# Two blocks of a shared expert computed behind the routed tiles, between the sums of the results

## What was changed

Blocks 2 and 3 of the shared expert leave `share_schedule`; only their transposes and splits (`st`) stay in front of the routed tiles. `tail_schedule` computes their six units behind the last routed tile, with seven of the sixteen result sums between them. Their down products go into banks 4 to 7, and the result sums of the same blocks are added into the same banks, so that their `sh_sum` falls away. The order of the blocks in the last stage becomes 2, 3, 0, 1; gate and up use banks 0 to 3 there, and other SBUF buffers.

```diff
+N_HOLD = 2
+SHARED_FIRST = N_BLK - N_HOLD
+TAIL = tuple(range(2, N_BLK)) + (0, 1)
...
+            tsg = [xte[:, i] for i in range(2)]
+            tta = [v[:].rearrange("p t k e -> p (t k e)") for v in (eqk, tmp)]
...
+        def gate_bank(q, n):
+            return 2 * (n % 2) + (2 if q < SHARED_FIRST else 0)
...
             half_sum(1)
-            for b in range(N_BLK):
-                half_sum(b * TT + 3)
-                if b < LAST:
-                    half_sum(b * TT + 5)
+            for i, b in enumerate(TAIL):
+                half_sum(i * TT + 3)
+                if i < LAST:
+                    half_sum(i * TT + 5)
                 ln_pow(("f", b))
...
             expert_act(1)
-            for b in range(N_BLK):
+            tail_schedule(gu=sh_act)
+            for b in TAIL:
...
             expert_dve(1)
-            for b in range(N_BLK):
-                dve.wait_ge(f_mm, TT * (b + 1))
+            tail_schedule(gu=sh_prod)
+            for i, b in enumerate(TAIL):
+                dve.wait_ge(f_mm, TT * (i + 1))
+                if b >= SHARED_FIRST:
+                    dve.wait_ge(s_dn, N_SH * (b + 1))
                 link(nc.vector.tensor_tensor(xb(b), tok_sum(2 * b), xb(b), ALU.add))
...
             def sh_down(q, i):
                 n = N_SH * q + i
                 pe.wait_ge(s_al, n + 1)
-                if i == 0:
+                if i == 0 and q < SHARED_FIRST:
                     pe.wait_ge(att_dn, N_BLK)
                     if q:
                         pe.wait_ge(s_ev, q)
+                if i == 0 and q == SHARED_FIRST:
+                    pe.wait_ge(y_ev, sum(TILES))
                 for t in range(TT):
                     tok = slice(t * P, (t + 1) * P)
-                    mm = product(ps[:, t // 2, tok_out(t)], [((sah[n % 2][:, tok], sal[n % 2][:, tok]), pair(shh[:, i], shl[:, i], 2 * D, D))],
+                    bank = (2 * q if q >= SHARED_FIRST else 0) + t // 2
+                    mm = product(ps[:, bank, tok_out(t)], [((sah[n % 2][:, tok], sal[n % 2][:, tok]), pair(shh[:, i], shl[:, i], 2 * D, D))],
                                  first=i == 0 and t % 2 == 0, last=i == N_SH - 1)
...
-            pe.wait_ge(s_ev, N_BLK)
+            pe.wait_ge(s_ev, SHARED_FIRST)
             pe.wait_ge(tab, 2)
             expert_pe(1)
 
-            def result_sum(t):
+            def result_sum(p):
+                t = tail_tile(p)
                 at, loads = result(1, t)
                 pe.wait_ge(pl_in[at], 16 * loads)
...
+                fresh = t // TT < SHARED_FIRST and t % 2 == 0
                 for k in range(n):
-                    mm = nc.tensor.matmul(ps[:, t // 2, tok_out(t)], ident[:], res[at][:, k], start=k == 0 and t % 2 == 0,
+                    mm = nc.tensor.matmul(ps[:, t // 2, tok_out(t)], ident[:], res[at][:, k], start=fresh and k == 0,
...
-            pe.wait_ge(y_ev, sum(TILES))
-            for t in range(NT):
-                result_sum(t)
+            tail_schedule(gu=sh_up, dn=sh_down, sums=result_sum)
...
-    for q in range(1, N_BLK):
+    for q in range(1, SHARED_FIRST):
...
+    for q in range(SHARED_FIRST + 1, N_BLK):
+        do(st, q, 0)
+        do(st, q, 1)
+
+
+def tail_schedule(gu=None, dn=None, sums=None):
...
+    units = [(q, i) for q in range(SHARED_FIRST, N_BLK) for i in range(N_SH)]
+    p = 0
+    for n, unit in enumerate(units):
+        do(gu, *unit)
+        if n:
+            do(dn, *units[n - 1])
+        for _ in range(min(n - 1, 2)):
+            do(sums, p)
+            p += 1
+    do(dn, *units[-1])
+    for p in range(p, NT):
+        do(sums, p)
```

More of the change, by code:

```diff
@@ L372, in build_program @@
             norms += [("a", b - 1)] * (b > 0) + [("e", b + 1)] * (b < LAST)
-        norms += [("a", LAST)] + [("f", b) for b in range(N_BLK)]
+        norms += [("a", LAST)] + [("f", b) for b in TAIL]
         n_rank = {n: i for i, n in enumerate(norms)}
@@ L389, in result, with tail_tile @@
                 return (t, 1) if t < TT else (t % 2, t // 2)
-            i = t % N_RES
-            return i, t // N_RES + 1 + (NT // 2 - 1 if i < 2 else 1 if i < TT else 0)
+            p = TAIL.index(t // TT) * TT + t % TT
+            i = p % N_RES
+            return i, p // N_RES + 1 + (NT // 2 - 1 if i < 2 else 1 if i < TT else 0)
+        def tail_tile(p):
+            return TAIL[p // TT] * TT + p % TT
         def combined(eng, layer, b):
@@ L429, in w_o_t, with share_g, share_a @@
             return pair(atth, attl, o_o + h * D, D)
+        def gate_bank(q, n):
+            return 2 * (n % 2) + (2 if q < SHARED_FIRST else 0)
+        def share_g(q):
+            return sgs if q < SHARED_FIRST else tsg
+        def share_a(q):
+            return ta if q < SHARED_FIRST else tta
         def v_part(v, i):
@@ L516, in results @@
                         sp.wait_ge(cb_dn[t % 2], t // 2)
-                    if layer == 1 and t >= N_RES:
-                        sp.wait_ge(f_mm, t - N_RES + 1)
+                    if layer == 1 and TAIL.index(b) * TT + t % TT >= N_RES:
+                        sp.wait_ge(f_mm, TAIL.index(b) * TT + t % TT - N_RES + 1)
                     sp.dma_start(res[i].bitcast(U32), y_of[:, t]).then_inc(pl_in[i], 16)
@@ L668, in _, with half_sum @@
             expert_rows(1)
-            def half_sum(t):
-                at, loads = result(1, t)
+            def half_sum(p):
+                at, loads = result(1, tail_tile(p))
                 pool.wait_ge(pl_in[at], 16 * loads)
@@ L890, in sh_act @@
                     act.wait_ge(s_t, n - 1)
-                nc.scalar.activation(sgs[n % 2], ps[:, 2 + 2 * (n % 2)], ACT.Silu).then_inc(s_sg, 1)
+                nc.scalar.activation(share_g(q)[n % 2], ps[:, gate_bank(q, n)], ACT.Silu).then_inc(s_sg, 1)
                 act.wait_ge(s_t, n + 1)
@@ L894, in sh_act @@
                     act.wait_ge(s_dn, n - 1)
-                nc.scalar.copy(sah[n % 2], ta[n % 2]).then_inc(s_ah, 1)
+                nc.scalar.copy(sah[n % 2], share_a(q)[n % 2]).then_inc(s_ah, 1)
             share_schedule(tl=lambda c: xt_out(2 * N_BLK - 1, c), route_act=lambda: routing_act(2 * N_BLK - 1),
@@ L1348, in sh_prod @@
                     dve.wait_ge(s_al, n - 1)
-                nc.vector.tensor_tensor(ta[n % 2], sgs[n % 2], ps[:, 3 + 2 * (n % 2)], ALU.mult).then_inc(s_t, 1)
+                nc.vector.tensor_tensor(share_a(q)[n % 2], share_g(q)[n % 2], ps[:, gate_bank(q, n) + 1], ALU.mult).then_inc(s_t, 1)
                 dve.wait_ge(s_ah, n + 1)
-                nc.vector.tensor_tensor(sal[n % 2], ta[n % 2], f32(sah[n % 2]), ALU.subtract).then_inc(s_al, 1)
+                nc.vector.tensor_tensor(sal[n % 2], share_a(q)[n % 2], f32(sah[n % 2]), ALU.subtract).then_inc(s_al, 1)
             def sh_sum(q):
@@ L1715, in sh_up @@
                     pe.wait_ge(t_lo, N_BLK * HEADS * 2)
-                for bank, o, done in ((2 + 2 * (n % 2), 0, s_g), (3 + 2 * (n % 2), D, s_u)):
+                for bank, o, done in ((gate_bank(q, n), 0, s_g), (gate_bank(q, n) + 1, D, s_u)):
                     product(ps[:, bank], [((shh[:, i, o + c * P:o + (c + 1) * P], shl[:, i, o + c * P:o + (c + 1) * P]),
@@ L1741, in _ @@
                            prefix=lambda: prefix(1), rows=lambda: rows(1), st=sh_t, gu=sh_up, dn=sh_down)
-            pe.wait_ge(s_ev, N_BLK)
+            pe.wait_ge(s_ev, SHARED_FIRST)
             pe.wait_ge(tab, 2)
             expert_pe(1)
-            def result_sum(t):
+            def result_sum(p):
+                t = tail_tile(p)
                 at, loads = result(1, t)
                 pe.wait_ge(pl_in[at], 16 * loads)
-                if t % 2:
-                    pe.wait_ge(cb_y[1], NT + t // 2 + 1)
-                n = 2 if t % 2 else TOP_K
+                if p % 2:
+                    pe.wait_ge(cb_y[1], NT + p // 2 + 1)
+                if p == 0:
+                    pe.wait_ge(y_ev, sum(TILES))
+                n = 2 if p % 2 else TOP_K
+                fresh = t // TT < SHARED_FIRST and t % 2 == 0
                 for k in range(n):
-                    mm = nc.tensor.matmul(ps[:, t // 2, tok_out(t)], ident[:], res[at][:, k], start=k == 0 and t % 2 == 0,
+                    mm = nc.tensor.matmul(ps[:, t // 2, tok_out(t)], ident[:], res[at][:, k], start=fresh and k == 0,
                                           stop=k == n - 1, skip_group_check=True)
                 mm.then_inc(f_mm, 1)
-            pe.wait_ge(y_ev, sum(TILES))
-            for t in range(NT):
-                result_sum(t)
+            tail_schedule(gu=sh_up, dn=sh_down, sums=result_sum)
 def mix_schedule(prep=None, scale1=None, t1=None, split=None, proj=None, conv=None, prod=None, out=None, x1=None, x1f=None,
@@ L1919, in share_schedule, with do @@
         do(ev, q)
+    for q in range(SHARED_FIRST + 1, N_BLK):
+        do(st, q, 0)
+        do(st, q, 1)
+def tail_schedule(gu=None, dn=None, sums=None):
+    def do(step, *a):
+        if step:
+            step(*a)
```

(2 more changed lines are left out.)

## What the kernel has to compute

```python
def _L1_ffn_ref(x, gate_weight, gate_up_weights, down_weights, shared_gate_up, shared_down):
    scores = softmax(x @ gate_weight.T)                 # 16 experts
    topk_weight, topk_idx = top_k(scores, 4)
    y = zeros_like(x)
    for e in range(16):
        w_e = sum(where(topk_idx == e, topk_weight, 0), axis=-1)
        y = y + w_e[:, None] * _glu_ffn(x, gate_up_weights[e], down_weights[e])   # hidden 176
    y = y + _glu_ffn(x, shared_gate_up, shared_down)    # shared expert, hidden 352
    return y                                            # then layernorm(x + y)
# _glu_ffn: silu(x @ gate.T) * (x @ up.T) @ down.T
```

## The kernel as it stood

| what | value |
|---|---|
| median of three runs | 1514.06 us |
| profiled execution, its own time | 1514.95 us |
| its span in the trace | 1513.0 us |
| PE busy | 1295.0 us (86%) |
| DVE busy | 905.7 us (60%) |
| ACT busy | 633.3 us (42%) |
| POOL busy | 611.5 us (40%) |
| share of PE in the chain that ended last | 66% |

### Profiler output for the unedited kernel

One profiled execution on the slowest core, in us unless ns is written; L12 is line 12 of the kernel. 1 busy time (PEld: TensorE's weight loads), 2 busy tenths in 40 slices (PEclk: granted clock), 3 DMA queues, 4 the chain that ended last, 5 costly groups with the idle time before them and its releaser, 6 DMA issues.

```text
span 1513.0 us, 22959 instructions
## 1 busy us (share of the span) xinstructions
PE 1295.0 (86%) x7292; PEld 1038.8 (69%) x7292; DVE 905.7 (60%) x2570; ACT 633.3 (42%) x1609; POOL 611.5 (40%) x586
## 2 busy tenths in 40 slices
PE   4697887259999899389999899999997799999976
PEld 3586786136556556288999899888896576666655
DVE  3556755525445455478788888788786544444436
ACT  5434421024434334165656565555564233333320
POOL 0322425657666666500011103422314415777743
PEclk9798988579999999599999999999999899999998
DMA  3100001379989998400000100100001137999967
GB/s 109 60 1 1 30 30 59 108 274 355 369 314 353 329 340 296 148 1 1 1 15 15 39 1 29 59 12 26 34 11 50 67 121 248 330 334 329 324 223 236
DMA packets 75238, 215.08 MB, mean 142 GB/s; under 512 B 13936, under 2 KB 35056, under 8 KB 75120
## 3 DMA queue, kind: packets, MB, share of 16 engines
q1 hardware_dynamic: 50160, 147.25, 27.4%
q0 software_dynamic: 22848, 64.28, 12.7%
q10 hardware_dynamic: 2112, 2.10, 0.4%
HBM read 170.97 MB, written 42.60 MB: 141 GB/s over the span
## 4 chain that ended last, share of the span: by engine, by line
PE 66%; DVE 14%; ACT 6%; DMA 5%; issue 5%; POOL 4%; SPq 0%; POOLq 0%; DVEq 0%; ACTq 0%
PE ps L444 33%; PE ps L1519 13%; PE ps L1542 9%; DMA xg<-xs,xix 3%; PE ps L1605 3%; PE ps L1508 2%; PE ps L1531 2%; POOL xs L574 2%; DVE xt L1008 1%; DVE cacc L966 1%; ACT pr L840 1%; DVE smx L1256 1%; PE ps L1462 1%; DVE bst L997 1%; DVE pr L1264 1%
## 5 line engine op out<-in xcount | busy, mean ns | idle before, releaser
L1519 PE MATMUL ps<-wg,xts 128*128 128x448 f32 (+1 forms) x696 | 297.0, 509 | 0.3 <-issue 0.3
L586 POOL DMA_INDIRECT xg<-xs,xix x174 | 168.0, 966 | 62.9 <-issue 51.6
L1542 PE MATMUL ps<-wg,ats 112*128 112x256 f32 (+1 forms) x696 | 191.2, 397 | 2.0 <-DVE ats L1196 1.0
L1542 PEld LDWEIGHTS ps<-wg,ats 112*128 112x128 f32 (+1 forms) x696 | 118.8, 190 | 97.5 <-DVE ats L1196 87.6
L574 POOL DMA_INDIRECT xs<-xt,slots x128 | 130.7, 1021 | 95.3 <-DVE slots L1093 58.0
L549 POOL TENSOR_TENSOR rstd<-vin,half_c 128x4 f32<-128x4 f32 x16 | 17.4, 1090 | 372.7 <-DVE vin L1002 372.7
L1196 DVE COPY ats<-ps 112x256 f32<-112x256 f32 (+1 forms) x174 | 73.5, 422 | 140.8 <-PE ps L1531 140.8
L592 POOL DMA_INDIRECT ys<-pl,yix x116 | 117.7, 1015 | 74.2 <-ACT pl L801 36.7
L786 ACT ACTIVATE sg<-ps 128x224 f32<-128x224 f32 (+1 forms) x174 | 59.1, 339 | 184.6 <-PE ps L1519 184.6
L840 ACT ACTIVATE pr<-ps,smx 128x256 f32<-128x256 f32 x256 | 117.6, 478 | 1.9 <-DVE smx L1258 1.7
L1519 PEld LDWEIGHTS ps<-wg,xts 128*128 128x128 f32 x696 | 106.1, 192 | 1.6 <-issue 1.3
(11 more groups left out here) (250 smaller groups left out, 3621.9 us busy)
## 6 DMA issues: line engine op xcount, KB each, us to landing
wg<-in_moe SPq DMA_DIRECT2D x95, 704.0 KB, 6.2
wg<-in_moe SPq DMA_DIRECT2D x79, 608.0 KB, 5.5
pl<-ys SPq DMA_DIRECT2D x18, 512.0 KB, 4.0
wg<-ys SPq DMA_DIRECT2D x14, 512.0 KB, 7.9
pl<-in_w_att SPq DMA_DIRECT2D x10, 512.0 KB, 7.7
mraw<-in_w_mix SPq DMA_DIRECT2D x7, 512.0 KB, 4.9
xg<-xs,xix POOLq DMA_INDIRECT x174, 5.1
xt<-in_x SPq DMA_DIRECT2D x4, 512.0 KB, 6.3
```

What stands on the lines that cost most here:

```text
L586: pool.indirect_dma_start(xg[g % NX][:].bitcast(U32), None, xs, bass.IndirectOffsetOnAxis(ap=xix[:, j:j + 1], axis=0)).then_inc(xg_in[g % ...
L1519: mm = nc.tensor.matmul(ps[:, 2 + g % 2, 0:n], xts[g % 2][:, c], wg[g % NW][:, c * n:(c + 1) * n], start=c == 0, stop=c == DC - 1, skip_gr ...
L1542: mm = nc.tensor.matmul(ps[:, 6 + g % 2, 0:D], ats[g % 2][0:n, k], wg[g % NW][0:n, o + k * D:o + (k + 1) * D], start=k == 0, stop=k == 1, ...
```

## A guess before measuring

The prediction took TensorE as the limit where work is taken away and the norm chain as setting the end: -27.5 us for the earlier routed tiles plus 16 us of tail gave -11.5 us, 1502.5 us, range 1495.5 to 1509.5.

## Measured

Change in run time: -0.83%.

The kernel after takes 1502.07 us (median of six executions, 1496.17 to 1504.71) beside 1513.62 us for the kernel before in the same runs (1509.56 to 1516.71): ratio 0.9917, 95% interval 0.9896 to 0.9937, so 11.5 us less. Its profiled execution took 1501.53 us, with a span of 1499.7 us. PE is busy 1290.0 us (86%), DVE 902.5 us (60%), ACT 633.4 us (42%), POOL 611.2 us (41%): the same matmuls in another order, and two of VectorE's block sums fewer.

What follows compares the result with a forecast made beforehand.

Steps and rivals of the forecast that it cites:

- the very number forecast: Whole kernel: 27.5 us gained by the earlier routed tiles, less 16 us of tail growth, gives -11.5 us.
- The routed stage starts 27.5 us earlier: Front of the routed tiles: blocks 2 and 3 leave, only block 3's transposes stay, so tiles start about 27.5 us earlier.
- Its end moves by the same amount, since TensorE paces it: Routed tiles: paced by TensorE, with routed data already waiting, so their end also moves about 27.5 us.
- VectorE's first sum comes at 32 us behind the last routed matmul instead of 16, and the four norms and the end follow as before: Tail: VectorE handles all six products before any norm; 32 + 22 + 9.3, about 64 us against 47.6.
- The norm chain, and not TensorE, sets the end: Tail: four norms stay serial behind VectorE's first sum, so their chain sets the end; tail grows by 16 us.
- The strongest way to a slower time: the tail's shared work at TensorE's low clock: Tail: 0.43 us a shared matmul instead of 0.23, some 21 us more, 1524 us; held unlikely, chance of slower 0.05.
- its tail term: Tail: six shared units of blocks 2 and 3, about 25 us on TensorE, make the tail 16 us longer.

Runs made afterwards that it cites:

- first trace: Profiled execution of the change itself (two blocks moved) in its first timing: 1501.53 us, median 1502.07 us beside 1513.62 us for the kernel before.
- third trace: The change itself, unaltered, timed on another chip beside the kernel with one block moved: 1502.28 us, ratio 0.9933 to the kernel before.
- second trace: The change itself, unaltered, timed once more to get another trace: 1500.21 us, ratio 0.9923 to the kernel before.
- eight traces: Kernel before, the change three times, one block moved twice, two moved with products left out (1484.25 us), block 2's statistics earlier (1497.60 us).

## Review

### Why the prediction was right, and where it was only partly right

The main cause: taking two shared blocks from in front of the routed tiles starts the routed stage 25.7 to 28.0 us earlier (three traces), and putting them behind it makes the tail 15.0 to 15.3 us longer, since only about 10 of the 25 us that they take on TensorE fit into time that it did not use while the stores landed and the results were loaded. That time can be estimated from the kernel before: TensorE idled 7.7 us there, and its first twelve result matmuls, at the low clock, took 2.6 us more than at the rate of the kernel after, 10.3 us together. With the moved products left out altogether the kernel took 1484.25 us, 28.3 us less than before; with them it took 1500.21 us in the same runs. The difference, 16.0 us, is their price in the tail. By the marks of the traces the front gave 27.2 us in the mean, the routed stage took back 1.5 us and the tail 15.1 us, 10.5 us net; so the medians' 11.5 us, the very number forecast, hold about 1 us that none of these parts shows, and meeting the forecast to the tenth is luck.

- *The routed stage starts 27.5 us earlier.* Right: 90.9 us from the attention's last sum to the first routed transposes became 65.2, 62.9 and 63.1 us.
- *Its end moves by the same amount, since TensorE paces it.* Nearly: the stage grew from 214.5 us to 216.5, 214.6 and 217.0 us. That TensorE paces it throughout is not shown any more. The first gather now came only 5.3 us (first trace) and 11 us (the others) ahead of the first routed transposes, 39.0 us before; TensorE's waits for gathered rows were 1.6, 0.5 and 2.1 us, 0.9 us before. In the first and the third trace the chain that ended last runs for long stretches (1217 to 1396, 1222 to 1296) through GpSimd, whose gather and scatter of a tile follow those of the tile before after 2.68 us, just TensorE's own time for a tile; in the second trace and in the kernel before it runs through TensorE. Whether this cost the 2.0 and 2.5 us was not tested.
- *VectorE's first sum comes at 32 us behind the last routed matmul instead of 16, and the four norms and the end follow as before.* Right in size: 31.6 us from that matmul's start instead of 16.5, then 22.4 us to the last block's sum and 9.2 us to the end (22.1 and 9.3 before). The tail grew by 15.1 us in the mean of three traces, where 16 had been forecast.
- *The norm chain, and not TensorE, sets the end.* This step was right for the smaller part only. With VectorE's first block sum and its statistics put ahead of the last shared product, TensorE's order untouched, the tail fell from 63.0 to 59.6 us, so VectorE's order did hold the end. But TensorE had no gap in the 31 us before the first sum, and in that run the second sum waited 2.06 us for TensorE. There TensorE worked without a gap from the last routed matmul to the second sum, 35.8 us, where the second sum had come after 24.2 us in the kernel before; from it to the end it is 23.8 us in both. So of some 15 us, 3.4 us hung on VectorE's order, and the other 11.7 us are TensorE's work ahead of the second sum, the opposite of what the step said.
- *The strongest way to a slower time: the tail's shared work at TensorE's low clock.* It did not happen. The granted clock is 1.00 from the last routed matmul to the first sum, the higher of the two levels (2.4 GHz); TensorE went from the tiles to the shared units without a pause. In the kernel before it idled 7.7 us there; the granted clock was 0.50, the lower level (1.2 GHz), over the 5.2 us that followed (1473.2 to 1478.4), and its first twelve result matmuls took 5.46 us (0.455 us each), whereas the first eight of the kernel after took 1.89 us (0.236 us each). The Trainium skill, "TensorE: Matmul & The Clock Gate", section "What's actually happening", tells of these two levels, the lower after idling and the higher after busy time; this trace agrees.
- *What the prediction did not say* is that its tail term is not even over the two blocks. With one block moved the front fell by 13.5 and 13.9 us and the tail rose by 1.9 and 1.6 us; timed twice, that kernel took 1504.83 and 1499.25 us, beside 1500.21 and 1502.28 us with two. From one block to two the front gains 13.5 us more (77.2 to 63.7 in the means) and the tail loses 13.4 us (49.7 to 63.0). By the parts the second block only changes its place; the totals, up to 5.6 us apart for one kernel, do not decide it.

### What to carry to other kernels

Work moved into a gap is free only as far as the gap reaches: measure the time that the engine does not use there (here some 10 of the 16.5 us from the last routed matmul to the first sum, by the estimate above), measure one unit of the work, and move no more than fits (one block of 12.5 us cost 1.6 to 1.9 us, the second 13.4 us). When work leaves the front of a stage, look at how far the stage's loads ran ahead: here that lead fell from 39.0 us to between 5.3 and 11 us. When work moves behind a stage, look through the program order of every engine in the new place: here VectorE finished all moved products before it touched a block's sum that, put ahead of the last product, ran 6.6 us sooner. Totals that spread by several microseconds from stages that nobody touched decide little between such variants; the distances between marks on either side of the edit do.

### What the runs showed of the hardware that was not expected

VectorE's norm of a block, four instructions, took more than twice as long while GpSimd added half sums. From the timeline of the kernel after, first beside half sums and at the end alone:

```profile
1472.47 1.25 POOL L694 TENSOR_TENSOR wg<-wg 128x512 f32<-128x512 f32 x1
1472.52 3.28 DVE L1030 TENSOR_SCALAR xt<-xt,mv,rstd 128x256 f32<-128x256 f32 x4 [1.16 <-POOL rstd L570]
1473.69 1.31 POOL L694 TENSOR_TENSOR pl<-pl 128x512 f32<-128x512 f32 x1
...
1494.88 1.38 DVE L1030 TENSOR_SCALAR xt<-xt,mv,rstd 128x256 f32<-128x256 f32 x4 [1.13 <-POOL rstd L570]
```

It is 3.28 us beside 1.38 us. The four norms took 3.28 and 3.27 us beside two half sums, 2.32 us beside one and 1.38 us beside none, about 0.95 us for each half sum, while the half sums kept their 1.25 to 1.31 us. With the statistics of the first block taken earlier, the first norm came after the half sums and took 1.37 us. The norms stand in a row at the end of the kernel, so the three that are slowed lengthen the tail by an estimated 4.7 us, before and after alike; only that one norm was freed in a run, and there the next sum waited for TensorE instead. The Trainium skill, "SBUF — State Buffer", section "SBUF: two separate sides", says of the ports that VectorE and GpSimd share, for a VectorE instruction in a two-port mode or with two SBUF inputs: "The shared pair is an exclusive lock, not a bandwidth split", and the one that comes second waits. These durations agree with that; whether the norm runs in such a mode, no run here shows.

The routed stage of the first experts, on which nothing was changed, began its last matmul anywhere from 599.9 to 610.0 us in the eight traces. That spread, 10.1 us, is nearly as large as the whole gain.
